# Interleaving the pair and the lone expert of the third block step by step

**Profiler page.** The page is one execution under the profiler, slowest core; times in us unless marked ns, Lnnn a source line. Parts: engine busy times, 40 slices in busy tenths (PEclk is TensorE's granted clock), DMA queues, the critical chain, the costliest instruction groups (busy, mean ns, idle before and its releaser), DMA issues.

```text
span 2547.5 us, 33343 instructions
## 1 busy us (share of the span) xinstructions
PE 1987.3 (78%) x14568; PEld 1080.6 (42%) x14568; DVE 528.1 (21%) x891; ACT 522.5 (21%) x978; POOL 261.0 (10%) x373
## 2 busy tenths in 40 slices
PE   9999999999768566557767766665667779899777
PEld 5753377335565222223333422222247437365343
DVE  6037710674353000000000000000033300000121
ACT  0159710894230000000000000000022111111100
POOL 1227700572000000000000000000000000000000
PEclk9999999999779877888888977877776799999979
DMA  5520022000504999999999999999930599897932
GB/s 193 136 112 1 1 112 112 1 1 1 223 1 170 428 428 430 429 430 429 427 429 428 428 429 427 411 429 424 429 159 0 246 428 373 348 420 302 380 141 88
DMA packets 80344, 686.67 MB, mean 270 GB/s; under 512 B 42953, under 2 KB 42953, under 8 KB 43346
## 3 DMA queue, kind: packets, MB, share of 16 engines
q1 hardware_dynamic: 80210, 684.67, 64.9%
HBM read 683.86 MB, written 0.79 MB: 269 GB/s over the span
## 4 chain that ended last, share of the span: by engine, by line
PE 49%; DMA 33%; ACT 10%; DVE 5%; issue 2%; SPq 1%; POOL 0%; DVEq 0%; ACTq 0%; POOLq 0%
DMA ring<-in_weights 17%; DMA late<-in_weights 16%; PE ps L637 8%; ACT ps L1497 5%; PE ps L1011 4%; PE ps L1022 3%; PE ps L1214 3%; PE ps L1190 3%; PE ps L950 3%; PE ps L776 2%; PE ps L1174 2%; PE ps L1231 2%; ACT late L1472 2%; PE ps L790 1%; PE ps L756 1%
## 5 line engine op out<-in xcount | busy, mean ns | idle before, releaser
L1011 PE MATMUL ps<-ring,scratch 128*32 128x256 f32 x3120 | 243.4, 460 | 160.9 <-DMA ring<-in_weights 160.9
L1824 DVE TENSOR_TENSOR scratch<-ps,qTs 128x1024 f32<-128x1024 f32 x192 | 231.2, 1222 | 204.2 <-ACT ps L1497 202.2
L1011 PEld LDWEIGHTS ps<-ring,scratch 128*32 128x32 f32 x3120 | 107.7, 129 | 293.3 <-DMA ring<-in_weights 203.1
L1955 DVE TENSOR_TENSOR scratch<-scratch,ps 128x128 f32<-128x128 f32 x96 | 27.7, 288 | 918.0 <-ACT scratch L1593 918.0
L1497 ACT ACTIVATE ps<-ps,bgr 128x1024 f32<-128x1024 f32 x192 | 204.8, 1084 | 30.4 <-PE ps L776 28.8
L776 PE MATMUL ps<-late 64*128 64x512 f32 x768 | 199.5, 624 | 10.8 <-DVE scratch L1824 9.7
L1011 PE MATMUL ps<-late,scratch 128*32 128x256 f32 x1488 | 121.7, 477 | 81.8 <-DMA late<-in_weights 72.5
L1593 ACT ACTIVATE scratch<-ps 128x128 f32<-128x128 f32 x96 | 26.6, 277 | 765.7 <-PE ps L1011 765.7
L1022 PE MATMUL ps<-ring,scratch 128*32 128x384 f32 x1040 | 136.7, 626 | 23.8 <-ACT scratch L1595 23.8
L552 POOL TENSOR_TENSOR scratch<-scratch 128x512 f32<-128x512 f32 x96 | 121.7, 1268 | 301.0 <-DVE scratch L1824 294.7
L532 POOL TENSOR_TENSOR late<-late,mask 32x256 f32<-32x256 f32 x192 | 113.4, 606 | 61.2 <-ACT late L1444 53.1
(11 more groups left out here) (337 smaller groups left out, 2456.8 us busy)
## 6 DMA issues: line engine op xcount, KB each, us to landing
ring<-in_weights SPq DMA_DIRECT2D x197, 2304.0 KB, 21.6
late<-in_weights SPq DMA_DIRECT2D x91, 2304.0 KB, 21.1
qTs<-in_qT SPq DMA_DIRECT2D x32, 96.0 KB, 3.0
x<-in_x SPq DMA_DIRECT2D x1, 768.0 KB, 4.5
out<-x SPq DMA_DIRECT2D x1, 768.0 KB, 3.6
sm<-in_small SPq DMA_DIRECT2D x1, 347.0 KB, 5.0
bgr<-in_small SPq DMA_DIRECT2D x16, 0.8 KB
scratch<-in_edges SPq DMA_DIRECT2D x1, 51.0 KB, 1.9
```

The costliest lines, as they stand in the source:

```text
L1011: last = mm(ps[32 * j:32 * j + 32, 0, 0:2 * P], xe[par][:, 3 * part + kk, :], unit(u)[:, b:b + 2 * P], start=part == 0 and kk == 0, stop=p ...
L1824: tt(prod(c)[:, bs, :, :], ps[:, b:b + 2, :].rearrange("p a (i n) -> p a i n", n=NB), q_re[:, c % 4, c // 4, :].rearrange("p (b i) -> p b ...
```

**Starting point.**

| what | value |
|---|---|
| median of 3 runs | 2560.45 us |
| profiled execution | 2549.09 us, span 2547.5 us |
| TensorE busy (page, part 1) | 1987.3 us, 78% of the span |
| VectorE busy, ScalarE busy | 528.1 us, 522.5 us (21% each) |
| HBM read | 683.86 MB, mean 269 GB/s over the span |
| loads of `ring` units, issue to landing | 197 x 2304.0 KB, 21.6 us |
| loads of `late` units, issue to landing | 91 x 2304.0 KB, 21.1 us |
| pair, up products on `ring` (L1214) | 756 instructions, 504 ns each |
| pair, down products on `ring` (L1231) | 756 instructions, 491 ns each |

**Reference program.**

```python
def _L2_ffn_ref(x, W1, b1, W2, b2, Wr1, br1, Wr2, br2):   # x 256 x 768, D = 768, F = 4 D
    h = jax.nn.relu(jnp.einsum('bsd,hd->bsh', x, Wr1) + br1)
    score = jnp.einsum('bsd,ed->bse', h, Wr2) + br2
    _, idx = jax.lax.top_k(score, 2)
    mask = (jax.nn.one_hot(idx, 8) > 0).any(axis=-2)
    w = jax.nn.softmax(jnp.where(mask, score, -jnp.inf), axis=-1)
    out = jnp.zeros_like(x)
    for e in range(8):
        mid = jax.nn.relu(jnp.einsum('bsd,fd->bsf', x, W1[e]) + b1[e])
        ye = jnp.einsum('bsf,df->bsd', mid, W2[e]) + b2[e]
        out = out + w[..., e:e + 1] * ye
    return out
...
x = x + _L2_ffn_ref(_layernorm(x, axis=-1)[None], ...)[0]
x = x + _L3_gnn_ref(_layernorm(x, axis=-1), edge_index, L3_gnn_W, L3_gnn_b)
x = x + _L3_ffn_ref(_layernorm(x, axis=-1)[None], ...)[0]
```

**Change tried.** The passes become pair (2, 7), lone 1, pair (3, 6), lone 0, pair (4, 5). The first two passes, and the next two, run together: each of 8 steps has one unit pair of the pair and one unit of the lone expert, and SyncE fetches the units in that order. Only the tokens of the first group are gathered ahead of it; those of the other three passes are gathered two feature blocks at a time in steps 3 to 5 of the first group. The bias table is made in four parts between copies of the gather, and the weighting of the one-hots is split and moved behind the first step's copy. The output of each pass is no longer kept in PSUM to the end, but added to `x` half by half.

```diff
-PASSES = ((2, 7), (0,), (3, 6), (1,), (4, 5))
+PASSES = ((2, 7), (1,), (3, 6), (0,), (4, 5))
+TOGETHER = ((0, 1), (2, 3), (4,))
 SLOTS2 = len(PASSES) * P
+SOON = slice(P, 3 * P)
+LATER = (slice(0, P), slice(3 * P, SLOTS2))
 UPE2 = FT2 // 3
-ORDER2 = [(r, U) for ranks in PASSES for U in range(UPE2) for r in ranks]
+ORDER2 = [(r, U) for g in TOGETHER for U in range(UPE2) for i in g for r in PASSES[i]]
...
-        pe_in2 = view(scratch, o, NH, P)
-        pwe2 = view(scratch, o + NH * P, N)
-        y2 = view(scratch, o + NH * P + N, D)
-        assert o + NH * P + N + D <= 8192
+        pe_in2 = [view(scratch, o + p * NH * P, NH, P) for p in range(2)]
+        o += 2 * NH * P
+        pwe2 = [view(scratch, o + p * N, N) for p in range(2)]
+        y2 = [view(scratch, o + 2 * N + p * D, D) for p in range(2)]
+        assert o + 2 * N + 2 * D <= 8192
...
                 if slot == OVW:
-                    sp.wait_ge(sem("out_taken"), 1)
+                    sp.wait_ge(sem("out_taken"), 2 * len(PASSES) + 1)
...
             def experts2():
                 g.wait_ge(sem("pw2_ready"), 1)
                 for i in range(len(PASSES)):
-                    if i:
-                        g.wait_ge(sem("turn2"), i)
-                    g.tensor_copy(pe_in2, p2[:, :, BLOCK[i]:BLOCK[i] + P]).then_inc(sem("stage2"), 1)
+                    if i > 1:
+                        g.wait_ge(sem("pw2_ready"), 2)
+                        g.wait_ge(sem("turn2"), i - 1)
+                    g.tensor_copy(pe_in2[i % 2], p2[:, :, BLOCK[i]:BLOCK[i] + P]).then_inc(sem("stage2"), 1)
...
-            def lone(i):
...
-            def twin(i):
...
+            def turned_weights(i):
+                pe.wait_ge(sem("stage2"), i + 1)
+                if i > 1:
+                    pe.wait_ge(sem("out_taken"), 2 * (i - i % 2))
+                for h in range(NH):
+                    last = nc.tensor.transpose(ps[:, 6 + i % 2, h * P:(h + 1) * P], pe_in2[i % 2][:, h, :],
+                                               ident[:, :])
+                last.then_inc(sem("turn2"), 1)
+
+            def combine_half(i, c):
+                final = i == len(PASSES) - 1
+                bank = 2 if final and c else 6
+                if c == 0:
+                    pe.wait_ge(sem("pwe2_ready"), i + 1 + (i % 2 == 0 and not final))
+                pe.wait_ge(sem("y2_ready"), i * 2 + c + 1)
+                if i + c and bank == 6:
+                    pe.wait_ge(sem("out_taken"), 2 * i + c)
+                for h in range(NH):
+                    if i == 0:
+                        mm(ps[:, bank + h, 0:HD], wT8[:, h * P:(h + 1) * P], b2r[:, c * HD:(c + 1) * HD],
+                           start=True, stop=False, skip_group_check=True)
+                    last = mm(ps[:, bank + h, 0:HD], pwe2[i % 2][:, h * P:(h + 1) * P],
+                              y2[i % 2][:, c * HD:(c + 1) * HD], start=i > 0, stop=True, skip_group_check=True)
+                last.then_inc(sem("combined2"), 1)
+
+            def lone_up(i, F):
+                u, ft = unit2_at(i, F // 3), F % 3
+                if ft == 0:
+                    arrived(u)
+                for k in range(KD):
+                    b = (ft * 12 + k) * P
+                    last = mm(ps[:, 1, 0:P], unit(u)[:, b:b + P], xsel2[:, k, BLOCK[i]:BLOCK[i] + P],
+                              start=k == 0, stop=k == KD - 1)
+                last.then_inc(sem("up2"), 1)
...
+            def lone_down(i, F):
+                u, ft = unit2_at(i, F // 3), F % 3
+                if F == 0 and i > 1:
+                    pe.wait_ge(sem("y2_ready"), 2 * (i - 2) + 2)
+                pe.wait_ge(sem("mid2"), lone_before(i) * FT2 + F + 1)
...
+            def together(i):
                 for U in range(UPE2):
-                    if U == 1:
-                        pe.wait_ge(sem("pwe2_ready"), i + 1)
-                    up(U)
-                    if U == 0:
-                        if i:
-                            combine2(i - 1, pwe2, y2)
-                        turn2(i, pe_in2)
-                    else:
-                        down(U - 1, 1)
-                    turn(U)
-                    down(U, 0)
-                down(UPE2 - 1, 1)
+                    twin_up(i, U, 0)
+                    lone_up(i + 1, 3 * U)
+                    if i and U < 2:
+                        combine_half(i - 2 + U, 0)
+                    twin_turn(i, U, 0)
+                    if i and U < 2:
+                        combine_half(i - 2 + U, 1)
+                    lone_down(i + 1, 3 * U)
+                    lone_up(i + 1, 3 * U + 1)
+                    twin_down(i, U, 0)
+                    lone_down(i + 1, 3 * U + 1)
+                    lone_up(i + 1, 3 * U + 2)
+                    twin_down(i, U, 1)
+                    lone_down(i + 1, 3 * U + 2)
+                    if U == 2:
+                        turned_weights(i)
+                        turned_weights(i + 1)
+                    if i == 0 and 3 <= U < 6:
+                        dispatch_later(2 * (U - 3))
+                        dispatch_later(2 * (U - 3) + 1)
+
+            def alone(i):
+                for U in range(UPE2):
+                    twin_up(i, U, U % 2)
+                    if U < 2:
+                        combine_half(i - 2 + U, 0)
+                    if U:
+                        twin_down(i, U - 1, 1)
+                    if U < 2:
+                        combine_half(i - 2 + U, 1)
+                    if U == 2:
+                        turned_weights(i)
+                    twin_turn(i, U, U % 2)
+                    twin_down(i, U, 0)
+                twin_down(i, UPE2 - 1, 1)
+
+            def dispatch_soon():
+                for k in range(KD):
+                    if k > 1:
+                        pe.wait_ge(sem(("xsel2_a", "xsel2_v")[k % 2]), k // 2)
+                    for h in range(NH):
+                        last = mm(ps[:, k % 2, 0:2 * P], xn[:, h, k * P:(k + 1) * P], p2[:, h, SOON],
+                                  start=h == 0, stop=h == NH - 1)
+                    last.then_inc(sem("xsel2_done"), 1)
+                pe.wait_ge(sem("xsel2_a"), KD // 2)
+                pe.wait_ge(sem("xsel2_v"), KD // 2)
+
+            def dispatch_later(k):
+                if k == 0:
+                    pe.wait_ge(sem("pwe2_ready"), 2)
+                elif k > 1:
+                    pe.wait_ge(sem(("xsel2_a", "xsel2_v")[k % 2]), KD // 2 + k // 2)
+                at = 0
+                for own in LATER:
+                    w = own.stop - own.start
+                    for h in range(NH):
+                        last = mm(ps[:, 6 + k % 2, at:at + w], xn[:, h, k * P:(k + 1) * P], p2[:, h, own],
+                                  start=h == 0, stop=h == NH - 1)
+                    at += w
+                last.then_inc(sem("xsel2_done"), 1)
 
             def experts2():
                 pe.wait_ge(sem("w2T_ready"), 1)
-                bias2()
                 pe.wait_ge(sem("onehots_ready"), 2)
-                dispatch2(p2, 0)
-                for i in range(len(PASSES)):
-                    if LONE[i]:
-                        lone(i)
+                dispatch_soon()
+                for group in TOGETHER:
+                    if len(group) == 2:
+                        if group[0]:
+                            pe.wait_ge(sem("xsel2_a"), KD)
+                            pe.wait_ge(sem("xsel2_v"), KD)
+                        together(group[0])
                     else:
-                        twin(i)
-                combine2(len(PASSES) - 1, pwe2, y2)
+                        alone(group[0])
+                for c in range(2):
+                    combine_half(len(PASSES) - 1, c)
...
+                for k in range(0, KD, 2):
+                    act.wait_ge(sem("xsel2_done"), k + 1)
+                    A(xsel2[:, k, SOON], ps[:, 0, 0:2 * P], ACT.Copy).then_inc(sem("xsel2_a"), 1)
+                act.wait_ge(sem("fb1_ready"), E2 // 2)
...
+                for group in TOGETHER:
+                    i = group[0]
+                    for U in range(UPE2):
+                        if len(group) == 1:
+                            if U == 2:
+                                weight(i)
+                            twin(i, U, U % 2)
+                        else:
+                            lone(i + 1, 3 * U)
+                            twin(i, U, 0)
+                            lone(i + 1, 3 * U + 1)
+                            lone(i + 1, 3 * U + 2)
+                            if U == 2:
+                                weight(i)
+                                weight(i + 1)
+                            if i == 0 and 3 <= U < 6:
+                                k = 2 * (U - 3)
+                                act.wait_ge(sem("xsel2_done"), KD + k + 1)
+                                A(xsel2[:, k, LATER[0]], ps[:, 6, 0:P], ACT.Copy)
```

(161 more changed lines are left out.)

81 lines of the change are left out of this document (10 added, 71 removed).

**Estimate beforehand.** TensorE was taken to bound both groups (287 us plus some 5 of stalls, ending near 2296) and transfers the last pair (72 plus about 12, ending 2380 against about 2414): about -33 us, so 2528 us, range 2508 to 2547.

**Outcome.** Faster: a run takes 0.76% less time than it did.

The changed kernel took 2538.7 us (median of 7 runs, 2535.13 to 2548.22) against 2560.45 us (7 runs, 2551.92 to 2561.39): ratio 0.9924, 95% interval 0.9907 to 0.9940, so 15 to 24 us less, where the forecast was 32 less. The profiled execution took 2546.25 us, its span 2544.6 us.

What follows compares the result with a forecast made beforehand.

Steps and rivals of the forecast that it cites:

- The early start: Ahead of the first group: early gather is two fifths of 15.2 us, no longer waits for the whole weight bias.
- The first group: Passes one and two together: TensorE bounds them with 137 us of work against 132 us of transfers, deferred gather extra.
- The second group: Passes three and four together: TensorE bounds them with 74.6 + 66.0 = 141 us of work against 132 us of transfers.
- 141 us of work: TensorE work of the second group: 74.6 us for the pair plus 66.0 for the lone expert.
- the 5 us of stalls: Over both groups: some 5 us for two combines split around VectorE's additions and more changes between 32-column and 128-column weights.
- The strongest objection: Interleaved steps: six changes at 0.5 us each lose 48 us over 16 steps, about 2575 us; slower by over 0.5%: 0.05.
- The last pass: Last pair, bound by transfers again: 72 us of units plus about 12 us, ending at 2380 against about 2414 before.
- first latency and last step: In the last pair's pass: about 12 us added to the transfer time of its units.
- the 72 us for 13 units: Last pair's transfers: of its 16 units three are already there, the other 13 take 5.5 us each.

**Why the prediction was right, and which of its terms missed.**

**The direction and the reason were right.** The forecast was that TensorE waits for weights in a pair's pass while the weight stream pauses in a lone expert's, and that mixing the two steps fills the waits. Main cause of the measured gain: interleaving. The changed kernel without it, with the passes one by one and everything else as changed, took 2560.08 us against 2560.29 for the kernel before (ratio 0.9992), and the stretch from the end of routing to the last combine 425.9 us against 425.6. With it, the ratio was 0.9924 and the stretch 410.7 us. With the interleaving, but the whole gather, bias table and weighting ahead of the first step as before, the kernel took 2548.8 us against 2561.27 (0.9954; 417.2 us).

**The early start: a small gain, eaten up by a product that moved.** Starting earlier made the first pass 4.5 us shorter with the passes one by one. Interleaved it made the first group 4.1 us shorter: the second step begins 12 us earlier, less 7.9 us of deferred gather. It shows no gain by itself because the change also moved the product of routing weights and expert biases out of a wait of TensorE into the first combine. There it cost 4.1 us with the passes one by one and 5.6 us interleaved. Both kernels with only one half of the change carry this cost, so their two results (0.3 us longer and 8.4 us shorter than before) sum to less than the 14.9 us of the whole. This split is worked out from the lengths of the passes; the kernel that moves only the bias product was not run.

**The first group: nearly right.** Forecast: it ends some 146 us behind a first unit pair near 2004, at about 2150 on the clock of the trace before. Measured, shifted by the 11.3 us by which the changed kernel's execution came later to this point: 2153.2, which is 3.2 us late. The pair's first product began at 2003.95 in that frame, as assumed; then the first step waited 1.9 us for the third unit, the lone expert's, which landed 21.2 us behind the end of routing.

**The second group: a term left out.** It was put at 141 us of work plus 5 of stalls, 146; it took 151.4, hardly less than the 153.3 before. The term left out is the bias product, which the diff moves into the first combine, in the first step of this group, where TensorE waits for no transfer; the forecast named the earlier start but not this move. Put back ahead of the gather, the two steps of the group change took 41.25 us instead of 46.89 and the whole second group 145.8, as forecast. Of these 5.6 us 3.4 are the product itself and 1.7 a fall of the granted clock (0.64 in the 4.8 us around its end) that appeared in each of the four interleaved kernels with the product there and not in the one without. VectorE's additions between the halves of two combines cost 1.1 to 1.2 us each, which the 5 us of stalls had covered. Each step also pays for changing between narrow and full products: a pair's step alone takes 9.03 us when no transfer holds it, the lone expert's three blocks 7.89, together 16.9, and interleaved 17.36, although the interleaving hides the pair's waits for VectorE and ScalarE. The strongest objection, 0.5 us for each of six changes, was too pessimistic: the lone expert's part grew by 0.88 us a step, and half of that is paid by those hidden waits. The Trainium skill says in TensorEngine Tiling (Array Packing), Key Properties, that changing the tiling mode drains TensorE; the trace agrees in kind, with 1.55 instead of 1.34 us for an up product that follows narrow ones and 1.49 instead of 1.29 for a down product that precedes them.

**The last pass: the largest miss.** Forecast 84 us (13 units of 5.5 us, and 12 us for first latency and last step), shorter than the 92 before; measured 94.7, longer than before. With half the bytes it took 82.45 us, so 84 is close to what TensorE needs and the transfers add 12. The term mis-sized most is the 72 us for 13 units. The last unit lands 80.6 us behind the start of the pass, and up to there the transfers moved 390 GB/s, while 5.5 us a unit holds only for 428. Part of the shortfall is a hole: from 2330.94 to 2336.94 us they moved 187 GB/s, with every slot taken until the first step's were released. The last step and combine behind the last unit took 14.1 us; the forecast's 12 for first latency and last step did not name the combine of 2.8 us.

Against the kernel before the pass lost 2.8 us, and its first long wait ended 2.9 us later, 33.7 us into the pass instead of 30.8. Both waits are for a transfer that lands 14.0 us after it starts; first the kernel before, whose pass starts at 2322.40, then the changed one, whose pass starts at 2315.94:

```profile
2339.00 14.04 DMA ring<-in_weights
2353.18 5.77 PE ps L1214 x48
```

```profile
2335.40 14.05 DMA ring<-in_weights
2349.59 4.08 PE ps L1240 x48
```

The transfer starts 16.6 us into the pass before and 19.5 us in the changed kernel, because two combines instead of one now stand ahead of the release of the first step's slots: VectorE's addition between the halves of the first costs 1.2 us on the path, a half of the second 1.5. The old order also had a lead, as its slots filled up during a lone expert's pass: there the transfers had all but stopped 5.6 us into the pass (70 GB/s from 2328.0 to 2338.5 us), in the changed kernel they kept moving until 15 us. But in both the slots were full before the release, so the lost lead does not explain this wait. With the combines moved behind the third and fifth step the pass took 91.99 us, and TensorE then waited already before the third step, for a transfer started at the pass's start that took 18.95 us to land; what the lost lead costs there was not measured.

**The size.** The forecast let the block end at 2380 instead of 2414, 34 us sooner, and the time fall by 32; the block became 14.9 us shorter, the time 15 to 24 us. Of the 19 us missing in the block, 10.7 are the last pass, 5.4 the second group and 3.2 the first. On the block alone the forecast of 34 was more than twice what came. The ratio stands for 19.5 us and the medians differ by 21.8, which is 5 to 7 us more than the block explains; why stays open, as outside it the profiled executions differed by up to 12.5 us in unchanged code. That the time came as near to the forecast as it did is in that part luck.

**What to carry to other kernels.**

Where one kind of step waits for transfers and the next for TensorE, mixing them can pay, at most up to the smaller of the two idle times. Then count again which engine is the bound, because work that was free in its waits may now cost its full duration: here a bias product did, and so did the deferred gather. Starting earlier was worth about 4 us here with and without the mixing, so price it by itself. When two changes are tested apart, look for a third that both test kernels carry. And look at the part that has no partner: what stands ahead of the first release of a buffer there delays every transfer behind it.

**What the runs showed of the hardware.**

A share of DMA time near 1 is not a rate: in the interleaved steps the engines were 0.98 busy at 405 GB/s, in a window of 20 us of the first pair before 1.01 at 427, with the same transfers of 2304 KB. What makes the difference was not tested. The Trainium skill (DMA: Bandwidth & Descriptors, Where 436 GB/s comes from) puts the ceiling of the 16 ports at 435 GB/s; no slice of 63.7 us on the pages before and after exceeds 430.

Where products with 8 rows of weights and products with 128 rows take turns on one bank (biases and combine), each instruction of either took 0.42 us, against 0.33 where the combine's follow one another. With the passes one by one, at a granted clock of 1.00, the bias product therefore cost its pass 4.1 us and not 3.4. In the interleaved kernel taking it out freed 5.6 us in the two steps of the group change, 1.7 of them because the granted clock stayed at 1.00, where it had fallen to 0.64 for 4.8 us. With the passes one by one it had not fallen beside the same product, so the product alone does not explain the fall; what does was not tested.
